# A projection, two normalisations and centroid scores as one pipeline over 32 tiles, with a running count for VectorE's waits

## The diff under test

The last layer calls a new function, `post_scores`, instead of `attn_post`. It does the same arithmetic with one VectorE operation less for each tile. Its steps over all 32 tiles are written out for each engine, with no hardware loop; each engine works on fixed lags, given to `tiles`. VectorE waits for a running count of its finished operations and never clears it, and its operations on two to four tiles are interleaved. The store of the rows moves from ScalarE's queue to SyncE's. The statistics of x have a ring of 8 in place of 4, the projection's output has 3 banks in place of 4, and the transposed rows have 2 banks in place of 1. The scores of all 32 tiles are copied out once at the end. The branches with `not last` aren't used by this call, and the first layer is as it was. The diff, with declarations left out:

```diff
--- before.py
+++ after.py
@@ -781,6 +781,198 @@
+def tile_of(ap,n):
+    return ap[128*n:128*n+128,:]
+
+def post_scores(nc,tag,ao,w_d,x_in,ident_d,x_out=None,z=None,gate=None,bias_d=None,g_d=None,b_d=None,cent_d=None,rows_d=None,scores=None):
...
+        RL=8; at=m.sb("at",[128,RL,DIM]); xt=m.sb("xt",[128,RL,DIM]); aT=m.sb("aT",[128,2,DIM])
+        RY=3; RT=4; s1=m.sb("s1",[128,RT,STAT]); s2=m.sb("s2",[128,RL,STAT]); t_=m.sb("t",[128,RT,DIM])
+        centred=m.sb("centred",[128,RT,DIM]); nT=m.sb("nT",[128,2,DIM])
+        T=m.ps("T",[128,2,512]); Y=m.ps("Y",[128,RY,512]); T2=m.ps("T2",[128,2,512]); SC=m.ps("SC",[128,512])
...
+        def tiles(n,*lags): return (n-k if 0<=n-k<NT else None for k in lags)
...
+                for n in range(NT+12):
+                    new,x,k=tiles(n,0,9,12)
+                    if new is not None:
+                        b,u=new//TILES,new%TILES
+                        sp.wait_ge(a_free,1).then_inc(a_free,-1)
+                        sp.dma_start(at[:,new%RL].rearrange("p (g c) -> p g c",g=GROUPS),ao[b*GROUPS:b*GROUPS+GROUPS,u*128:u*128+128,:].rearrange("g p c -> p g c")).then_inc(a_loaded[new%RL],16)
+                        sp.wait_ge(x_free,1).then_inc(x_free,-1)
+                        sp.dma_start(xt[:,new%RL],tile_of(x_in,new)).then_inc(x_loaded[new%RL],16)
+                    if x is not None and not last:
+                        sp.wait_ge(x_ready,1).then_inc(x_ready,-1)
+                        sp.dma_start(tile_of(x_out,x),xo[:,x%RL]).then_inc(x_stored[x%RL],16)
+                    if k is not None:
+                        sp.wait_ge(n_keep,1).then_inc(n_keep,-1)
+                        if last:
+                            sp.wait_ge(x_normal,1).then_inc(x_normal,-1)
+                            sp.dma_start(tile_of(rows_d,k),rows[:,k%RL].rearrange("p i d -> p (i d)")).then_inc(x_stored[k%RL],16)
+                        else: sp.dma_start(tile_of(zs_d,k),zs[:,k%RL]).then_inc(zs_kept[k%RL],16)
+            @block.gpsimd
+            def _(pool):
+                nc.gpsimd.memset(half[:],-0.5).then_inc(half_done,1)
+                pool.wait_ge(half_done,1)
+                for n in range(2,NT+5):
+                    y,x=tiles(n,2,5)
+                    count=0
+                    if y is not None:
+                        pool.wait_ge(var1,1).then_inc(var1,-1)
+                        nc.gpsimd.tensor_tensor(s1[:,y%RT,10:11],s1[:,y%RT,8:9],half[:,0:1],ALU.pow).then_inc(pool_done,1); count+=1
+                    if x is not None:
+                        pool.wait_ge(var2,2).then_inc(var2,-2)
+                        nc.gpsimd.tensor_tensor(s2[:,x%RL,10:12],s2[:,x%RL,8:10],half[:],ALU.pow).then_inc(pool_done,1); count+=1
+                    pool.wait_ge(pool_done,count).then_inc(pool_done,-(count))
+                    if y is not None: nc.gpsimd.tensor_scalar(s1[:,y%RT,12:13],s1[:,y%RT,6:7],s1[:,y%RT,10:11],-1.0,ALU.mult,ALU.mult).then_inc(rstd1,1)
+                    if x is not None:
+                        if last: pool.sem_inc(root_given,1)
+                        nc.gpsimd.tensor_scalar(s2[:,x%RL,12:13],s2[:,x%RL,6:7],s2[:,x%RL,10:11],-1.0,ALU.mult,ALU.mult).then_inc(rstd2,1)
+            @block.tensor
+            def _(pe):
+                pe.sem_inc(a_free,RL); pe.sem_inc(x_free,RL); pe.sem_inc(y_free,RY); pe.sem_inc(n_turned,RL); pe.sem_inc(centred_free,RT)
+                pe.wait_ge(consts,NCONST)
+                if last: pe.wait_ge(half_done,2)
+                for n in range(NT+9):
+                    new,p,s,k=tiles(n,0,1,9,7)
+                    if new is not None:
+                        pe.wait_ge(a_loaded[new%RL],16).then_inc(a_loaded[new%RL],-16)
+                        for c in range(KC):
+                            mm=pe.transpose(T[:,new%2,128*c:128*c+128],at[:,new%RL,128*c:128*c+128],ident[:])
+                        mm.then_inc(t_full,1)
+                    if p is not None:
+                        pe.wait_ge(aT_ready,1).then_inc(aT_ready,-1)
+                        pe.sem_inc(a_free,1)
+                        pe.wait_ge(y_free,1).then_inc(y_free,-1)
+                        for c in range(KC):
+                            mm=pe.matmul(Y[:,p%RY,0:DIM],aT[:,p%2,128*c:128*c+128],w[:,c,:],start=c==0,stop=c==KC-1 and not last)
+                        if last: mm=pe.matmul(Y[:,p%RY,0:DIM],ones[:],bias[:],start=False,stop=True)
+                        mm.then_inc(y_full,1)
+                    if s is not None:
+                        pe.wait_ge(nT_ready,1).then_inc(nT_ready,-1)
+                        pe.sem_inc(n_turned,1)
+                        for c in range(KC):
+                            mm=pe.matmul(SC[:,COLS*s:COLS*s+COLS],nT[:,s%2,128*c:128*c+128],proj[:,c,:],start=c==0,stop=c==KC-1)
+                        if s==NT-1: mm.then_inc(sc_full,1)
+                    if k is not None:
+                        pe.wait_ge(n_ready,1).then_inc(n_ready,-1)
+                        pe.sem_inc(n_keep,1)
+                        if not last: pe.sem_inc(centred_free,1)
+                        for c in range(KC):
+                            mm=pe.transpose(T2[:,k%2,128*c:128*c+128],n_of(k)[:,128*c:128*c+128],ident[:])
+                        mm.then_inc(t2_full,1)
+            @block.scalar
+            def _(act):
+                nc.scalar.preload_act_table(ACT.Exp)
+                for stored in x_stored: act.sem_inc(stored,16)
+                if not last:
+                    for kept in zs_kept: act.sem_inc(kept,16)
+                    act.sem_inc(x_normal,RL)
+                for n in range(NT+8):
+                    y,x,k,new=tiles(n,3,6,8,0)
+                    if y is not None:
+                        act.wait_ge(rstd1,1).then_inc(rstd1,-1)
+                        nc.scalar.activation(t_[:,y%RT],Y[:,y%RY,0:DIM],ACT.Identity,bias=s1[:,y%RT,12:13],scale=s1[:,y%RT,10:11]).then_inc(t_ready,1)
+                    if x is not None:
+                        act.wait_ge(rstd2,1).then_inc(rstd2,-1)
+                        nc.scalar.activation(rows[:,x%RL,1] if last else z[:,x,:],x_of(x),ACT.Identity,bias=s2[:,x%RL,12:13],scale=s2[:,x%RL,10:11]).then_inc(x_normal,1)
+                        if not last:
+                            act.wait_ge(centred_ready,1).then_inc(centred_ready,-1); act.wait_ge(n_turned,1).then_inc(n_turned,-1); act.wait_ge(zs_kept[x%RL],16).then_inc(zs_kept[x%RL],-16)
+                            nc.scalar.activation(zs[:,x%RL],centred[:,x%RT],ACT.Copy,scale=s2[:,x%RL,11:12]).then_inc(n_ready,1)
+                    if k is not None:
+                        act.wait_ge(t2_full,1).then_inc(t2_full,-1)
+                        nc.scalar.activation(nT[:,k%2],T2[:,k%2,0:DIM],ACT.Copy).then_inc(nT_ready,1)
+                    if new is not None:
+                        act.wait_ge(t_full,1).then_inc(t_full,-1)
+                        nc.scalar.activation(aT[:,new%2],T[:,new%2,0:DIM],ACT.Copy).then_inc(aT_ready,1)
+            @block.vector
+            def _(dve):
+                V=nc.vector
+                if last:
+                    V.memset(ones[:],1.0).then_inc(half_done,1)
+                dve.wait_ge(consts,NCONST)
+                issued=0; x_made=0; centred_made=[]
+                for n in range(2,NT+7):
+                    y,x,new,k=tiles(n,2,5,4,6)
+                    if new is not None:
+                        dve.wait_ge(t_ready,1).then_inc(t_ready,-1)
+                        dve.sem_inc(y_free,1)
+                    if y is not None:
+                        dve.wait_ge(y_full,1).then_inc(y_full,-1)
+                        V.bn_stats(s1[:,y%RT,0:6],Y[:,y%RY,0:DIM]).then_inc(dve_done,1); issued+=1
+                        y_sums=issued
+                    if x is not None:
+                        dve.wait_ge(dve_done,x_made)
+                        if not last: dve.sem_inc(x_ready,1)
+                        dve.sem_inc(x_free,1)
+                        V.bn_stats(s2[:,x%RL,0:6],x_of(x)).then_inc(dve_done,1); issued+=1
+                        x_sums=issued
+                    if y is not None:
+                        dve.wait_ge(dve_done,y_sums)
+                        V.bn_aggr(s1[:,y%RT,6:8],s1[:,y%RT,0:6]).then_inc(dve_done,1); issued+=1
+                        y_moments=issued
+                    if x is not None:
+                        dve.wait_ge(dve_done,x_sums)
+                        V.bn_aggr(s2[:,x%RL,6:8],s2[:,x%RL,0:6]).then_inc(dve_done,1); issued+=1
+                        x_moments=issued
+                    if y is not None:
+                        dve.wait_ge(dve_done,y_moments)
+                        V.tensor_scalar(s1[:,y%RT,8:9],s1[:,y%RT,7:8],LN_EPS,None,ALU.add).then_inc(var1,1)
+                    if x is not None:
+                        dve.wait_ge(dve_done,x_moments)
+                        V.tensor_scalar(s2[:,x%RL,8:9],s2[:,x%RL,7:8],LN_EPS,None,ALU.add).then_inc(var2,1)
```

(70 more changed lines are left out.)

## The program it belongs to

```python
# ao: output of the heads; x: the tokens' rows, 4096 x 256, all float32
x = x + _layernorm(ao @ o_w.T + o_b)         # projection, bias, normalisation, residual
f = _layernorm(x)                            # input of the last network
norm = layer_norm(f, ln_g, ln_b)             # second normalisation, with a gain and an offset
scores = norm @ centroids.T                  # 8 scores for each token
sort_by_expert = balanced_assignment(scores) # needs the scores of all tokens
```

## Where the time went without the edit

| | |
|---|---|
| median of 3 runs | 3411.65 us (3403.93 to 3411.71) |
| profiled execution | 3403.33 us |
| its span in the trace | 3401.6 us |
| mean granted TensorE clock | 0.887 |
| busy: PE, DVE, ACT, POOL | 80%, 58%, 48%, 28% of the span |
| first and last product of the stage (L677) | start at 2827.8 and 2965.7 us |
| last copy of the stage on ScalarE (L717) | starts at 2984.57 us |

### One profiled run, no edit

How to read it: one execution, slowest core, us unless ns; L and a number is a source line. 1 busy time by engine, 2 the same in 40 slices (tenths; PEclk the granted TensorE clock), 3 DMA queues, 4 the chain that set the end, 5 groups by cost and what they waited for, 6 DMA issues and landing times. The chain is left out here.

```text
span 3401.6 us, 63393 instructions
## 1 busy us (share of the span) xinstructions
PE 2729.3 (80%) x16332; PEld 1619.0 (48%) x16333; DVE 1966.6 (58%) x4600; ACT 1625.9 (48%) x2553; POOL 959.6 (28%) x1653
## 2 busy tenths in 40 slices
PE   8699999999977449995399959688888887718887
PEld 5333333333324438874388724344444444415554
DVE  3488888888845353335533354576667754556641
ACT  3277777777754433333333334366666663302212
POOL 1411111111126115541155444322222213403333
PEclk9699999999995569995599979799999996759999
DMA  6501010010013102214022166111111104322331
GB/s 168 168 20 24 14 25 19 19 25 13 19 40 113 56 16 69 68 58 149 14 69 68 59 174 183 44 26 25 31 26 30 25 10 121 119 92 70 99 100 61
DMA packets 365685, 215.08 MB, mean 63 GB/s; under 512 B 284782, under 2 KB 345842, under 8 KB 364791
## 3 DMA queue, kind: packets, MB, share of 16 engines
q1 hardware_dynamic: 231224, 106.71, 11.8%
q10 hardware_dynamic: 116416, 54.53, 5.5%
q0 software_dynamic: 17920, 52.46, 4.9%
HBM read 129.20 MB, written 85.98 MB: 63 GB/s over the span
## 5 line engine op out<-in xcount | busy, mean ns | idle before, releaser
L339 ACT ACTIVATE att_pr<-att_S 128x1024 f32<-128x1024 f32 (+1 forms) x896 | 836.1, 941 | 427.5 <-ACTq L346 424.4
L379 DVE TENSOR_REDUCE att_mparts<-att_S 128x2 f32<-128x1024 f32 x640 | 777.1, 1225 | 169.1 <-DVEq L375 165.2
L255 PE MATMUL att_S<-att_qT,att_kT 64*128 64x512 f32 (+3 forms) x1792 | 430.0, 472 | 46.4 <-PEq L250 42.1
L271 PE MATMUL att_OP<-att_pr,att_vn 128*32 128x512 f32 (+3 forms) x3584 | 451.1, 564 | 1.0 <-PEq L265 0.7
L243 PE MATMUL att_S<-att_kT,att_qT 64*128 64x512 f32 (+3 forms) x1792 | 391.0, 430 | 74.1 <-PEq L237 62.7
L255 PEld LDWEIGHTS att_S<-att_qT,att_kT 64*128 64x128 f32 x1792 | 175.0, 184 | 471.9 <-issue 460.7
L179 POOL COPY att_vn<-att_raw 128x256 f32<-128x256 f32 x64 | 25.4, 396 | 1148.6 <-POOLq L178 1148.6
L243 PEld LDWEIGHTS att_S<-att_kT,att_qT 64*128 64x128 f32 x1792 | 188.0, 190 | 173.0 <-issue 167.1
L385 DVE CUSTOM_DVE_ANT_0 att_unused<-att_S,att_mask 128x128 f32<-128x128 f32 (+3 forms) x512 | 228.3, 488 | 69.9 <-DVEq L375 69.9
L1067 POOL DMA_INDIRECT experts_xs<-scaled,ffn_source x144 | 140.2, 974 | 353.2 <-SPq L1060 163.5
L1164 DVE COPY experts_y<-experts_Y 128x256 f32<-128x256 f32 x144 | 61.2, 425 | 223.3 <-DVEq L1163 223.3
(11 more groups left out here) (291 smaller groups left out, 4913.0 us busy)
## 6 DMA issues: line engine op xcount, KB each, us to landing
qkv<-qkv_y ACTq DMA_DIRECT2D x64, 384.0 KB, 3.4
att_raw<-qkv SPq DMA_DIRECT2D x96, 256.0 KB, 3.3
rows<-post_rows ACTq DMA_DIRECT2D x32, 384.0 KB, 2.7
ffn_w<-in_w ACTq DMA_DIRECT2D x12, 1024.0 KB
ao<-att_aon SPq DMA_DIRECT2D x32, 256.0 KB, 2.8
post_at<-ao SPq DMA_DIRECT2D x64, 128.0 KB, 3.1
scaled<-rms_zs SPq DMA_DIRECT2D x64, 128.0 KB, 1.7
rms_rows<-mixed SPq DMA_DIRECT2D x32, 256.0 KB, 3.6
```

What stands on the lines that cost most here:

```text
L255: mm=pe.matmul(S[:,b,h,f:512],kT[r,s,kt*128:kt*128+128],qT[r,s,c*512+f:c*512+512],start=True,stop=not diag)
L271: mm=pe.matmul(OP[32*j:32*j+32,f:512],vn[:,s,kt,h,:],pr[:,n%4,h,f:512],start=kt<2,stop=g in last_groups,skip_group_check=True)
L339: nc.scalar.activation(pr[:,n%4,:,f:512],S[:,ring["e",n],:,f:512],ACT.Exp,scale=exp_scale).then_inc(s_free[ring["e",n]],1)
L379: nc.vector.tensor_reduce(mparts[:,s,:,2*qt+half],S[:,b,:,0:width(qt,half)],AX.X,ALU.max).then_inc(end,1)
```

## A guess before measuring

VectorE's step bounds the full clock, TensorE the half clock. After a TensorE-bound start, 22 tiles at 2.85 us save 45 us; the drain adds 0, clock falls take back 8: net 37 us, 3375 us predicted, between 3362 and 3397 us.

## On the chip

New time over old: 0.9836, so faster.

The changed kernel takes 3351.45 us (median of 4 runs, 3349.32 to 3357.88), the kernel before in the same comparison 3409.24 us: a ratio of 0.9836, with a 95% interval of 0.9817 to 0.9855. That is 57.8 us less by the medians, and 49 to 62 us by the interval. In the two profiled executions the spans are 3401.6 and 3349.3 us, 52.3 us apart.

The account below looks back on a forecast made before the run.

Parts of the forecast that it names:

- VectorE's step: Last layer's tiles at full clock: 2.85 us after the change, from 2.52 us busy and a third of a microsecond of waits.
- the time set aside for the clock: Last layer's tiles: 8 us taken back from the gain for a stretch or two in which TensorE's clock falls again.
- the end of the pipeline: The drain after the last tiles: longer by two lags but with shorter steps, so 0 us of change.
- the start: First tiles of the stage: TensorE at half clock is the limit until about 2857 us, some 10 tiles at 3.4 us.
- the long steps: VectorE steps of 8.53 us with 4.78 us of waiting, put at loop edges; unrolling the tiles removes these edges.
- TensorE's need: TensorE's work in one step at full clock: 2.36 us, 83% of the predicted 2.85 us, so the clock mostly holds.
- the last product: End of the products: the last one starts near 2920 instead of 2965.7 us, 45 us less.
- The way to the other side: Clock never rises, unrolled code gets instructions slowly: 22 tiles at 5.2 us take 114 us, about 3418 us; slower: chance 0.03.

## Review

### Why the prediction was wrong

The forecast was 3375 us, within 3362 to 3397 us; the measured time is 3351.45 us. The direction was right and the gain, 37 us by the forecast, was too small by 15 us against the 52.3 us between the two profiled executions. What failed is the sum: VectorE's step, the time set aside for the clock and the end of the pipeline, put at nothing, were mis-sized by 7.3, 8 and 5.7 us; the start was off by 5 us the other way; and the long steps were put down to the wrong mechanism.

**The main cause of the outcome.** VectorE hardly stands any more between its operations. The stage runs from the first statistics of the projection on VectorE to the last copy of scores, with one step for each tile. Before, a step at the full clock took 3.95 us, of which VectorE was idle for 1.36 us in four places, each behind a drain, which is a wait until all that it has issued is done. After, those idle times are gone, VectorE alone would need 2.27 us by my estimate, and the step of 2.52 us is set by TensorE, which is busy for 5.00 of every 5.00 us from 2830 to 2915 us and has the full clock from 2865 to 2920 us. The 23 steps from the ninth tile to the last went from 106.7 to 59.7 us, 47.0 of the 54.7 us that the stage lost.

With the order and lags of the changed kernel but a count that is cleared at three drains a step, the step is 3.09 us and the kernel takes 3367.08 us; with four waits for everything issued but nothing cleared, 2.86 us and 3361.45 us; with each wait on just the operation it needs, 2.52 us and 3351.45 us. In the stage, the waits and the clearing together are 19.9 us (122.4 to 102.5 us), of which the longer step itself is 22 x 0.57 = 12.5 us; the rest is a stretch at the half clock and a slower start and end. The scores copied once in place of four times are another 10.8 us (157.8 to 147.0 us). The 24.6 us between 147.0 and 122.4 us came with everything else that was changed, which wasn't taken apart. The forecast named the idle time behind the drains rightly, but not what it consists of: 0.04 us for a wait and 0.10 us for each clearing, signal or further wait behind it.

**VectorE's step at 2.85 us: mis-sized.** The forecast took the 2.52 us of busy time for work that stays and added a third of a microsecond of waits. The busy time itself shrinks: operations that don't wait start 0.35 us apart at 0.43 us each, which before happened only between two drains and now happens through most of the step. VectorE alone needs 2.27 us, an estimate from the kernels with one and three operations of 0.33 us more (2.60 and 3.26 us a step). At the 2.52 us that TensorE sets, the 22 steps behind the tenth tile are 22 x 0.33 = 7.3 us shorter than forecast. TensorE's need was put at 2.36 us, from its busy time and the count of its instructions in a stretch in which it waited; with no gap left between its instructions a step takes it 2.52 us.

**The start: 5 us too early.** The forecast let the clock rise at 2857 us with ten tiles done at 3.4 us each. Its own figures don't give that: ten tiles from 2827.8 us end at 2861.8 us. In the changed kernel the clock rose after 2862 us, and the tenth tile's statistics began at 2863.35 us. This ate most of what the shorter steps gave: the last product came at 2918.0 us, against 2920 in the forecast.

**Eight microseconds for the clock: not needed.** The forecast held that TensorE, busy for 83% of a step, would mostly keep the clock, and set 8 us aside for a stretch or two at the half clock. In the changed kernel TensorE is busy all the time and there was none. With longer steps there was: with the cleared count, at TensorE busy for 3.98 to 4.68 of 5.00 us, the clock fell for 10 us, and with three VectorE operations more, at 3.82 to 4.60 of 5.00 us, it fell twice. With waits for everything issued and nothing cleared, at 4.54 to 4.90 of 5.00 us, it held. The page "TensorE: Matmul & The Clock Gate" of the Trainium skill says, in its Part 1, that the slow clock is the default and that activity releases it. The trace agrees, and shows it slow in doing so: TensorE was busy for 5.00 of every 5.00 us from 2830 us on, at 0.50, and had the full clock only after 2862 us.

**The end of the pipeline, put at no gain: 5.7 us.** The forecast let the longer lags and the shorter steps of the end cancel. From the last tile's statistics to the last copy of scores it was 19.9 us and is 14.2 us, although it has two steps of lag more. Its steps are shorter too, by VectorE's timelines 3.9 us a step before and 2.07 us after:

```profile
2970.86 0.42 DVE L744 TENSOR_TENSOR post_rows<-post_t,post_xt 128x256 f32<-128x256 f32 x1 [0.93 <-DVEq L743]
2974.75 0.43 DVE L744 TENSOR_TENSOR post_rows<-post_t,post_xt 128x256 f32<-128x256 f32 x1 [1.15 <-DVEq L743]
```

```profile
2922.23 0.48 DVE L955 SCALAR_TENSOR_TENSOR post_rows<-post_centred,post_s,post_bm 128x256 f32<-128x256 f32 x1
2924.30 0.48 DVE L955 SCALAR_TENSOR_TENSOR post_rows<-post_centred,post_s,post_bm 128x256 f32<-128x256 f32 x1
```

These terms add up: 37 forecast, + 2 for the last product (7.3 less 5.3), + 8 for the clock, + 5.7 for the end of the pipeline is 52.7 us, against 52.3 measured between the spans. It agrees so closely partly by luck: the forecast rounded 45.7 to 45 us, and what follows the stage took 1.2 us more in the changed kernel (416.4 for 415.2 us).

**The loop's edges: the wrong mechanism.** The forecast put the steps of about 8.5 us, with 4.78 us of idle time on VectorE, down to the edges of the hardware loop. They don't come from there. With the loop written out and nothing else changed, the long steps stay, with the same 4.78 us, and the ratio to the kernel before is 1.0013 (1.0002 to 1.0024). With the scores of all tiles kept in their bank and copied once as well, the long steps go, and the stage is 10.8 us shorter (157.8 to 147.0 us). It was TensorE's wait for the bank of scores to be copied and given back, 3.73 us of its idle time at one of them, every eight tiles. That the change got rid of the long steps as forecast was luck in this respect: it removes that wait as well.

**The way to the other side,** a clock that never rises and slow instruction supply in written-out code, 3418 us: the clock did rise, and the loop written out alone cost 0.1%, with VectorE's step still at 3.95 us.

**What stays open.** Between the kernel before with one copy of scores (3.95 us a step) and the changed kernel with a cleared count (3.09 us), order, lags, rings and banks, the queue of the store, signals sent by the operations themselves and one operation less were changed together. The count of queue instructions in the last section fits the idle times on both sides, but the changes weren't run one by one. The clock rose between 2852 and 2877 us in these profiles, with TensorE busy for 4.87 us or more of each full 5.00 us from 2830 us to the window of the rise; why it differs wasn't found. For the changed kernel I estimate it at up to 7 us, three steps at 4.75 in place of 2.52 us, the difference to the kernel with waits for everything issued.

### What to carry to other kernels

Where one engine does short dependent operations, look at the idle time between the end of one and the start of the next, and count the waits and signals that stand there: let each operation signal by itself, wait on a count that is never taken back, and put another tile's operation between producer and consumer. A step that repeats at a period of the data (every eight tiles) may belong to a buffer's hand-over and not to the loop that happens to have the same period; TensorE's own releaser told it here. When a faster engine brings the limit to TensorE, compute the step from TensorE's own instructions laid end to end, and judge the clock by the state that the change leads to: here TensorE was busy without a gap, and the 8 us set aside for a fall weren't needed.

### What the runs showed of the hardware

The idle time on VectorE between two operations with a drain between them follows one count: 0.04 us, and about 0.10 us for each further instruction of its queue that the program has between them. A wait that takes its count back adds one such instruction, and so does a signal. The plain wait alone: 0.04. Wait and signal, or wait and clearing: 0.14 or 0.15. Wait, clearing and one signal: 0.23 or 0.24. In the kernel before, with the clearing and two signals it was 0.33 us, and with the clearing, two signals and two further waits that clear 0.55 us (0.04 + 5 x 0.10 = 0.54). The same instructions cost 0.05 us at most when VectorE still works on an operation as they pass, as in a step of the changed kernel.

The page "VectorE: DVE Perf Modes" of the Trainium skill says in its section "The DRAIN you can't avoid" that eight copies with a semaphore after each took as long as with one after the last only. No run here shows that by itself, as VectorE's operations in the stage all send a signal in each of these kernels. Its section "Rules for kernel authors" advises, for chained operations, to reduce the number of operations and not of semaphores. For waits and clearings these runs differ: with the same operations the step is 2.86 us with four plain drains and 3.09 us with three cleared ones, and VectorE alone needs 2.27 us, by estimate, with waits on just the operation needed. So here the measurement decides, for operations of 0.14 to 0.48 us.

The granted clock of TensorE was 0.50 from 2830 us on and rose to 1.00 after 23 to 47 us in these profiles. In the changed kernel it then stayed at 1.00 from 2865 to 2920 us with TensorE busy for 4.85 us or more of each 5.00 us, and in the kernel with waits for everything issued from 2880 to 2930 us, at 4.54 us or more.
